# Order of three pieces of work on GpSimd and ScalarE, and where a quad's products with the values stand on TensorE, in a vision transformer tower

**Profiler page.** The page is one execution under the profiler, slowest core; times in us unless marked ns, Lnnn a source line. Parts: engine busy times, 40 slices in busy tenths (PEclk is TensorE's granted clock), DMA queues, the critical chain, the costliest instruction groups (busy, mean ns, idle before and its releaser), DMA issues.

```text
span 4726.6 us, 118758 instructions
## 1 busy us (share of the span) xinstructions
PE 4265.1 (90%) x37256; PEld 2929.7 (62%) x37256; DVE 2971.1 (63%) x8668; ACT 2648.0 (56%) x6209; POOL 2161.1 (46%) x2759
## 2 busy tenths in 40 slices
PE   6999999999999999999999999999999999999986
PEld 4666666666666666666666666666666666666653
DVE  4666666666666666666666666666666666666662
ACT  1455655655555555555556556556555555555553
POOL 3444444444444444444444444444444444444432
PEclk8899999999999999999999999999999999999997
DMA  3344444444444445435444444444444444454331
GB/s 94 76 72 73 75 72 73 71 73 76 70 70 78 72 66 80 74 62 81 74 66 77 71 73 73 73 74 70 72 78 70 68 79 73 64 81 75 62 50 24
DMA packets 389120, 337.47 MB, mean 71 GB/s; under 512 B 56016, under 2 KB 380752, under 8 KB 380752
## 3 DMA queue, kind: packets, MB, share of 16 engines
q1 hardware_dynamic: 389072, 336.85, 43.3%
HBM read 81.23 MB, written 19.37 MB: 21 GB/s over the span
## 4 chain that ended last, share of the span: by engine, by line
PE 66%; issue 10%; POOL 10%; ACT 8%; DVE 6%; DVEq 0%; POOLq 0%; SPq 0%; ACTq 0%; DMA 0%
PE sc_bank L912 11%; PE mx_bank L890 11%; PE work L976 10%; PE work L987 9%; PE av_bank L933 8%; PE work L933 4%; PE work L963 4%; PE work L944 3%; POOL rstd L397 3%; ACT xn L550 2%; DVE maxes L646 2%; PE work L998 2%; PE work L1119 2%; POOL tok L432 2%; POOL res L424 2%
## 5 line engine op out<-in xcount | busy, mean ns | idle before, releaser
L646 DVE TENSOR_REDUCE maxes<-mx_bank 128x2 f32<-128x394 f32 (+1 forms) x3072 | 1645.3, 560 | 950.5 <-PE mx_bank L890 929.7
L507 ACT ACTIVATE probs<-sc_bank 128x394 f32<-128x394 f32 (+1 forms) x3072 | 1435.5, 498 | 484.2 <-PE sc_bank L912 476.6
L890 PE MATMUL mx_bank<-stack_k,stack_q 96*128 96x197 bf16 (+1 forms) x6144 | 1021.7, 253 | 187.1 <-DVE maxes L646 176.7
L912 PE MATMUL sc_bank<-stack_q,stack_k 99*128 99x197 bf16 (+1 forms) x6144 | 1036.0, 252 | 67.9 <-ACT probs L507 59.1
L890 PEld LDWEIGHTS mx_bank<-stack_k,stack_q 96*128 96x128 bf16 (+1 forms) x6144 | 547.1, 107 | 574.9 <-DVE maxes L646 281.4
L380 POOL TENSOR_TENSOR parts<-rest,ones 128x394 bf16<-128x394 f32 x384 | 324.0, 844 | 1266.4 <-DVE rest L689 1266.4
L912 PEld LDWEIGHTS sc_bank<-stack_q,stack_k 99*128 99x128 bf16 (+1 forms) x6144 | 532.6, 106 | 317.8 <-ACT probs L507 253.0
L1018 PE MATMUL work<-const,xin 128*128 128x192 f32 (+1 forms) x3072 | 544.9, 327 | 0.9 <-DVE down_b L636 0.8
L933 PE MATMUL av_bank<-probs,val 128*32 128x197 f32 x8192 | 528.6, 341 | 0.0
L1018 PEld LDWEIGHTS work<-const,xin 128*128 128x128 f32 (+1 forms) x3072 | 456.9, 166 | 28.4 <-DVE down_b L636 1.3
L523 ACT ACTIVATE parts<-work,const 128x394 bf16<-128x394 f32 x384 | 226.0, 589 | 430.6 <-PE work L976 426.1
(11 more groups left out here) (121 smaller groups left out, 6532.7 us busy)
## 6 DMA issues: line engine op xcount, KB each, us to landing
xin<-x_dram SPq DMA_DIRECT2D x64, 1182.0 KB, 5.2
stack_q<-parts SPq DMA_DIRECT2D x768, 98.5 KB, 3.6
stack_k<-parts SPq DMA_DIRECT2D x768, 98.5 KB, 5.0
stack_q<-parts SPq DMA_DIRECT2D x768, 49.2 KB, 4.4
stack_k<-parts SPq DMA_DIRECT2D x768, 49.2 KB, 2.4
out_dram<-res SPq DMA_DIRECT2D x64, 192.0 KB
out_dram<-res SPq DMA_DIRECT2D x64, 103.5 KB
stack_q<-mparts SPq DMA_DIRECT2D x384, 9.2 KB
```

The costliest lines, as they stand in the source:

```text
L507: nc.scalar.activation(probs[0:ROWS[T], q % 2, T, 2 * hp:2 * hp + 2, :], sc_bank[step % 2][0:ROWS[T], 0:2 * S].rearrange("p (h s) -> p h s ...
L646: nc.vector.tensor_reduce(maxes[0:ROWS[T], 2 * b + T, h:h + 2], mx_bank[step % 2][0:ROWS[T], 0:2 * S].rearrange("p (h s) -> p h s", h=2), ...
L890: last = nc.tensor.matmul(mx_bank[step % 2][0:ROWS[T], h * S:(h + 1) * S], part(stack_q[s], KS, h0 + h, b, COLS[T]), part(stack_k[s], KS, ...
L912: last = nc.tensor.matmul(sc_bank[step % 2][0:ROWS[T], h * S:(h + 1) * S], part(stack_k[s], KM, h0 + h, b, COLS[T]), part(stack_q[s], KM, ...
```

**Timings so far.**

| | before |
|---|---|
| time, median of 3 | 4728.9 us |
| profiled execution, its own time | 4728.42 us |
| its span | 4726.6 us |
| granted TensorE clock, mean | 0.965 |
| PE busy | 4265.1 us (90%) |
| DVE busy | 2971.1 us (63%) |
| ACT busy | 2648.0 us (56%) |
| POOL busy | 2161.1 us (46%) |
| chain that ended last | PE 66%, issue 10%, POOL 10%, ACT 8%, DVE 6% |

**Reference program.**

```python
x = (tokens - mean) / sqrt(var + eps) * ln_w + ln_b          # over the whole image
att = softmax(q @ k.T / 4)                                   # 12 heads, block weights
h = tokens + att @ v
h = h + attn(layernorm(h))                                   # second attention, w_proj, b_proj
out = relu(layernorm(h) @ W1.T + b1) @ W2.T + b2             # the kernel folds W2 with Wo
h = h + layernorm(out @ Wo.T + bo) * gamma + beta
```

**Change tried.** On GpSimd, the token rows (`tok`) and the scales and shifts of `h1` now come ahead of the two residual adds of the output (`res`); before it was `res`, scales and shifts, `tok`. On ScalarE, the normalisation of the feed-forward rows (`row_norm(1, ...)`) now stands between the evacuations of the second attention's values of image 0 and of image 1, not behind both. On TensorE, both row tiles' matmuls with the probabilities come in one run behind the third step's scores (j = 2), not T = 0 behind j = 1 and T = 1 behind j = 3; the semaphore that tells of the products follows the run.

```diff
@@ GpSimd, body
+                if B.a:
+                    if B.c1:
+                        pool.wait_ge(h1_done, IMGS * (i + 1))
+                    nc.gpsimd.tensor_tensor(tok[:], tok_next[:], c("bv1")..., ALU.add).then_inc(tok_kept, 1)
+                if B.c1:
+                    scales_and_shifts(0, i, mv_done[0], eps_added[0], rstd_done[0], shift_done[0])
+                if B.c3:
                     if above(32 * u):
                         pool.wait_ge(stored, 32 * u)
                     for b in range(IMGS):
                         pool.wait_ge(yg_done, IMGS * u + b + 1)
                         nc.gpsimd.tensor_tensor(image(res, b), image(yg, b), image(h2b, b),
                                                 ALU.add).then_inc(res_done, 1)
-                if B.c1:
-                    scales_and_shifts(0, i, ...)
-                if B.a:
-                    ...
-                    nc.gpsimd.tensor_tensor(tok[:], ...).then_inc(tok_kept, 1)
@@ ScalarE, body
                 if B.c1:
-                    values(B, 1)
+                    values(B, 1, (0,))
                 if B.c2:
                     row_norm(1, h2, xn2, shift_done[1], i - 1, xn_done[1])
+                if B.c1:
+                    values(B, 1, (1,))
+                if B.c2:
                     evacuate(B, "ft", fT)
@@ TensorE, core
-                        if scores is not None and q > 0 and j % 2 == 1:
-                            times_values(scores, q - 1, j // 2)
+                        if scores is not None and q > 0 and j == 2:
+                            times_values(scores, q - 1)
...
-                for h in range(4):
-                    last = nc.tensor.matmul(av_bank[four % 2][...], val[s][:, 2 * b + T, 4 * four + h, :],
-                                            probs[:, q % 2, T, h, :], start=T == 0, stop=T == 1)
-                if T == 1:
-                    last.then_inc(av_full, 1)
+                for T in range(2):
+                    for h in range(4):
+                        last = nc.tensor.matmul(av_bank[four % 2][...], val[s][:, 2 * b + T, 4 * four + h, :],
+                                                probs[:, q % 2, T, h, :], start=T == 0, stop=T == 1)
+                last.then_inc(av_full, 1)
```

More of the change, by code:

```diff
@@ L419, in body @@
                                                 ALU.mult).then_inc(yg_done, 1)
+                if B.a:
+                    if B.c1:
+                        pool.wait_ge(h1_done, IMGS * (i + 1))
+                    nc.gpsimd.tensor_tensor(tok[:], tok_next[:], c("bv1").unsqueeze(1).broadcast_to((P, NT, D)),
+                                            ALU.add).then_inc(tok_kept, 1)
+                if B.c1:
+                    scales_and_shifts(0, i, mv_done[0], eps_added[0], rstd_done[0], shift_done[0])
+                if B.c3:
                     if above(32 * u):
@@ L425, in body @@
                                                 ALU.add).then_inc(res_done, 1)
-                if B.c1:
-                    scales_and_shifts(0, i, mv_done[0], eps_added[0], rstd_done[0], shift_done[0])
-                if B.a:
[L429 to L433, removed]
                 if B.c1:
@@ L533, in high_max, with values @@
                 nc.scalar.mul(mneg[s][:], work[k][0:HEADS, 0:W], -1.0).then_inc(read[k], 1)
-            def values(B, s):
-                for b in range(IMGS):
+            def values(B, s, images=range(IMGS)):
+                for b in images:
                     k, n = B.job(f"v{s + 1}_{b}")
@@ L916, in core, with times_values @@
                             last.then_inc(sc_full, 1)
-                        if scores is not None and q > 0 and j % 2 == 1:
-                            times_values(scores, q - 1, j // 2)
+                        if scores is not None and q > 0 and j == 2:
+                            times_values(scores, q - 1)
                         between(step)
-            def times_values(scores, q, T):
+            def times_values(scores, q):
                 s, u, number, lent = scores
                 four, b = divmod(q, IMGS)
[L926 to L931, removed]
-                for h in range(4):
-                    last = nc.tensor.matmul(av_bank[four % 2][2 * DH * h:2 * DH * (h + 1), b * S:(b + 1) * S],
-                                            val[s][:, 2 * b + T, 4 * four + h, :],
-                                            probs[:, q % 2, T, h, :], start=T == 0, stop=T == 1)
-                if T == 1:
-                    last.then_inc(av_full, 1)
+                pe.wait_ge(exp_done, STEPS * number + 4 * (q + 1))
+                if b == 0 and four != 1 and above(FOURS * number + four // 2):
+                    pe.wait_ge(av_read, FOURS * number + four // 2)
+                if b == 0 and four == 1 and above(lent):
+                    pe.wait_ge(read[LENT], lent)
+                for T in range(2):
+                    for h in range(4):
+                        last = nc.tensor.matmul(
+                            av_bank[four % 2][2 * DH * h:2 * DH * (h + 1), b * S:(b + 1) * S],
+                            val[s][:, 2 * b + T, 4 * four + h, :], probs[:, q % 2, T, h, :],
+                            start=T == 0, stop=T == 1)
+                last.then_inc(av_full, 1)
             def attention_rows(B, s, four, number):
@@ L1035, in whole_core @@
                     attention_rows(B, s, 1, scores[2])
-                    times_values(scores, QUADS - 1, 0)
-                    times_values(scores, QUADS - 1, 1)
+                    times_values(scores, QUADS - 1)
                 if maxima is not None:
```

**Forecast.** TensorE was taken to set the pace inside a core, with chains through GpSimd and ScalarE leaving it idle between cores. -1.8 - 1.2 + 1.6 = -1.4 us a unit, x 64 = -90 us: 4640 us, 8 in 10 within 4550 to 4740.

**Outcome.** New time over old: 0.948, so faster.

The changed kernel takes 4484.1 us (median, 4482.6 to 4485.2), the kernel before 4728.9 us: ratio 0.948, 95% interval 0.947 to 0.950, or 244.8 us less. Forecast were 4640 us and a range of 4550 to 4740. The profiled execution has a span of 4483.0 us and a mean granted clock of 0.985 instead of 0.965.

The account below looks back on a forecast made before the run.

Parts of the forecast that it names:

- run of 16: Merged matmuls with the probabilities: 0.2 us a quad gained on TensorE, but exponentials delayed; about 1.6 us a unit lost.
- token order: Token rows between the cores: `tok` and scales first on GpSimd end 1.8 us earlier, so TensorE gains 1.8 us.
- FFN order: FFN rows between the cores: ScalarE's norm starts 1.3 us earlier, TensorE waits for it; 1.2 us gained.
- the coupling: Inside a core, the next third score pair waits for two exponentials behind the run: 2.6 us a quad against 2.4.
- the start of an attention: Start of each core, counted with the longer quads in the about 1.6 us a unit lost.
- The transposes between the quads: Work put between the steps, such as transposes, hides in the wait, so the loss is not 10 x 0.2 us.
- The strongest way to the other side: Coupling costs 0.3 us in all ten quads and the starts, 3.5 us a unit; orders give 2.5: about 4790 us.
- near 4450: Time in us if ScalarE keeps up and the run gains its 0.2 us a quad; held unlikely.

**Why the forecast was wrong: the clock was not in the sum, and the run of 16 was mis-sized.**

The main cause of the outcome is the two new orders (tokens and scales ahead of the output rows on GpSimd, the FFN norm ahead of the second image's values on ScalarE). With these two alone, and the products with the values left in two runs of 8, the kernel took 4461.5 us against 4728.7. They act in two ways. They shorten two chains that TensorE waits for, and by that they end the falls of TensorE's clock, which cost 1.50 us in each unit (two images, 64 in all) of the kernel before.

The terms of the forecast, in us per unit, with what each measured as a mean of 45 steady units (71.68 us before, 67.67 after; the 244.8 us are 61 times the difference, as the first and last units are not steady). The lengths are those of the place between the two attentions at which the token rows are made, and of the place with the FFN rows, each from the start of the last exponential of one attention to the start of the first of the next:

| term | forecast | measured | from |
|---|---|---|---|
| token order | -1.8 | -1.50 | 18.65 to 17.15 us, both at full clock |
| FFN order | -1.2 | -1.34 | 20.63 to 19.29 us, both at full clock |
| granted clock | not in the sum | -1.50 | 20.14 to 18.65 us with the gaps filled by unused matmuls, no order changed |
| run of 16 | +1.6 | +0.32 | 67.35 to 67.67 us on top of both orders |
| sum | -1.4 | -4.0 | 71.68 to 67.67 us |

**The token order**, "it should gain the 1.8": the mechanism was right, and the size nearly. GpSimd's `tok` had stood behind 2.27 us of `res`. VectorE's embedding rows started 5.43 us after the second image's h1 was ready, now 3.83 us after it, 1.60 earlier where 1.8 was forecast; they wait for the shift now and no more for `tok`. TensorE's longest idle time at this place fell from 2.01 to 0.41 us.

**The FFN order** (the norm starts 1.3 us earlier and TensorE waits for it), "I give it 1.2": right. With this order alone the place became 1.33 us shorter; the longest idle time of TensorE there fell from 1.07 to 0.49 us.

**The clock** was left out, and this is the first step that failed: the sum has no term for it, and gives no reason for that. The forecast priced the idle time of 2.0 us as 2.0 us at most. The matmuls behind it ran at half the clock for 3.4 us in each unit: a pair took 1.68 us at the granted 0.50 and 0.85 us at 1.00. The trace of the kernel before shows this in stretches of a few us, but its page hardly does: a unit of 71.7 us with 3.4 us at half still has a mean of 0.976, and the steady slices of the page's clock row read 9 (90% or more) before and after the change alike. That the fall comes from the idle time was shown by filling it: with 14 unused matmuls a unit in the two gaps and no order changed, the kernel kept the full clock in all 45 units and took 4640.1 us instead of 4729.5, 89.3 us less for more work. A kernel with only the FFN order agrees without extra work: its gap at the token rows is 2.0 us in all units, a fall follows in 17 of 45, and the place takes 20.34 us with the fall and 18.74 without. The Trainium skill, in "TensorE: Matmul & The Clock Gate", section "HAM oscillation — how this bites in real kernels", tells of a kernel whose DMA waits of about 3 to 5 us between bursts of matmuls bring the clock gate back, so that each next burst starts at the low clock. The trace agrees in kind, but the waits are shorter here: 2.0 us, and 1.1 us with smaller ones near it.

Neither order does this alone. With the token order alone the kernel took 4625.1 us: the falls left the token rows and came behind the FFN rows, in 32 of 45 units. With the FFN order alone it took 4596.3 us: they stayed at the token rows, in 17 of 45 units. In the first the falls cost 1.27 us a unit (1.09 at the FFN rows, 0.18 in the attention behind them), in the second 0.70, against 1.50 in the kernel before. So the two savings alone, 103.6 and 133.2 us, do not add up to the 267.2 us of both together.

**The run of 16**, "about 1.6 us a unit lost": the coupling that was forecast is there, and the term was mis-sized, +0.32 measured. This is the second step that failed. The next third pair of scores waits for two exponentials that could not start before the run was over, so a quad (four pairs of scores with their exponentials) of 2.37 us took 2.61 at one place in each unit and 2.75 to 2.79 at four others, where the forecast had 2.6. So the coupling was rather more than forecast; what surrounds it was valued wrongly. The two attentions became longer by 0.67 and 0.45 us, but the two places behind them became shorter by 0.40 us each, as the last run of 8 inside each attention moved from behind the last score pair to ahead of it. And the start of an attention, counted as a loss, is a gain: with no products ahead of the third step of quad 1, the time from the third exponential of quad 0 to that of quad 1 fell from 2.73 to 2.20 us in the second attention and from 2.69 to 2.57 in the first. The transposes between the quads hide in the wait, as was forecast (2.92 to 2.40 us in that quad). In the sum this is +0.32 us a unit: the changed kernel is 22.7 us slower than the one with the two orders alone. Put alone into the kernel before, the run of 16 cost 40.5 us, 0.58 us a unit; falls of the clock were added there (52 instead of 45 in 45 units).

The strongest way to the other side, that the coupling costs 3.5 us a unit, was far from what happened. The forecast's other remark, "near 4450" if ScalarE keeps up with the run, came near the measured 4484.1 us by luck: ScalarE does not keep up, and the gain that it lacked was the clock's.

What stays open: why a fall comes in every unit in one kernel and in 17 of 45 in another with the same gap of 2.0 us, and why with both gaps open it comes behind the token rows alone in the kernel before, but behind the FFN rows too (11 of 52) once the run of 16 is put into it. With the FFN order alone the 17 falls come every second or third unit, in a rhythm, though the gap is the same each time; so where a unit stands in time plays a part, and how is not shown. No run varied the length of a gap step by step.

**What to carry to other kernels.**

Look at the granted clock in short stretches behind each idle time of TensorE, not at its mean or in tenths: a gap has a second price in the matmuls behind it, and a shorter gap may give it back. A fall can move to the next gap when one is closed, so take two gaps together before you judge either; filling a gap with unused matmuls shows the price of the clock without touching an order. Merging matmul runs saved TensorE some time here (0.81 us for a run of 16, 0.94 for two of 8) but held up ScalarE, which needed the scores behind the run; price such a change by the loop between the two engines, with its start and its end.

**What the runs showed of the hardware.**

TensorE's granted clock fell from 1.00 to 0.50 for 3.4 us behind a gap of 2.0 us in a kernel that keeps TensorE busy for 90% of its time, and behind one of 1.1 us with smaller ones near it. Over 45 units the kernel before had 45 falls, the one with both gaps filled none. I had not expected that seven unused matmuls in a wait could leave the time as it was (4721.7 us) and fourteen in two waits make the kernel 1.9% faster.
